# Attention accumulation of odd head pairs: from GpSimd to VectorE

## What was changed

The adds into `ctx_sb` of the odd steps j, which GpSimd did, are done by VectorE like those of the even steps. The waits stay as they are written.

```diff
         last["u_free"] = tp
-        eng = "V" if j % 2 == 0 else "G"
+        eng = "V"
         if j == 0:
             tg = plan.op(eng, lambda g, buf=buf: g.tensor_copy(
                 out=ctx_sb.ap(), in_=buf.ap()),
```

## What the kernel has to compute

```python
qkv = jnp.einsum('nlck,cki->nlci', xc, Wqkv) + bqkv
q, k, v = jnp.split(qkv, 3, axis=-1)
scores = jnp.einsum('nlcd,nled->nldce', q, k) / Kk ** 0.5
attn = jax.nn.softmax(scores, axis=-1)
ctx = jnp.einsum('nldcm,nlcd->nldm', attn, v)
...
out = jnp.einsum('nlck,ko->nlco', ctx, Wout) + bout
...
x = x + layernorm(attn(layernorm(x)))
x = x + layernorm(ffn(layernorm(x)))   # silu(gate) * up, then down; hidden 8192
```

## Where the time went without the edit

| what | value |
|---|---|
| time, median of 3 runs | 6895.86 us (6891.2 to 7073.42) |
| the profiled execution | 6886.33 us, span of the slowest core 6884.8 us |
| busy: TensorE, VectorE, ScalarE, GpSimd | 46%, 46%, 30%, 15% of the span |
| chain that ended last: VectorE, TensorE, ScalarE, GpSimd | 28%, 22%, 13%, 9% |
| granted TensorE clock, mean of each core | 0.802 to 0.805 |

### One profiled run, no edit

The page is one execution under the profiler, slowest core; times in us unless marked ns, Lnnn a source line. Parts: engine busy times, 40 slices in busy tenths (PEclk is TensorE's granted clock), DMA queues, the critical chain, the costliest instruction groups (busy, mean ns, idle before and its releaser), DMA issues.

```text
span 6884.8 us, 47352 instructions; the slowest of 8 cores (6859.8 to 6884.8 us)
## 1 busy us (share of the span) xinstructions
PE 3168.0 (46%) x15285; PEld 1479.9 (21%) x15536; DVE 3144.7 (46%) x3552; ACT 2054.5 (30%) x2953; POOL 1044.0 (15%) x162
## 2 busy tenths in 40 slices
PE   0000010110107685862186958503859675069994
PEld 0000000000003332330033333201323332034441
DVE  0000026556555655656565556465656564721112
ACT  0000022332333434432244344323443433222110
POOL 0000002122221211212111212111212121200000
PEclk9999999655558797976597979756979797579997
DMA  9999940000004142321132323202313221134432
GB/s 114 111 110 110 111 51 0 6 6 0 6 0 129 68 135 71 126 77 43 33 136 74 135 74 125 66 30 61 131 62 132 84 97 61 34 110 144 156 141 88
DMA packets 177940, 558.92 MB, mean 81 GB/s; under 512 B 49568, under 2 KB 65952, under 8 KB 174496
## 3 DMA queue, kind: packets, MB, share of 16 engines
q1 hardware_dynamic: 171840, 444.69, 19.0%
q0 software_dynamic: 5856, 111.18, 14.3%
HBM read 641.83 MB, written 125.83 MB: 112 GB/s over the span
## 4 chain that ended last, share of the span: by engine, by line
DVE 28%; PE 22%; another core or an unknown queue 14%; ACT 13%; POOL 9%; issue 8%; DMA 5%; DVEq 1%; ACTq 0%; SPq 0%; POOLq 0%
PE dps L415 9%; POOL ctx_sb L330 9%; DVE es_sb L321 5%; PE gps L353 5%; PE ups L363 5%; DVE zs_sb L741 4%; DVE es_sb L726 4%; DVE zs_sb L735 4%; DMA x2s_sb<-x2h 3%; ACT es_sb L763 3%; DMA wd_sb<-wdc 3%; DVE xn_sb L793 2%; ACT kd_sb L262 2%; DVE x2scr L524 1%
## 5 line engine op out<-in xcount | busy, mean ns | idle before, releaser
L330 POOL TENSOR_TENSOR ctx_sb<-ctx_sb,es_sb 128x4096 bf16<-128x4096 bf16 x128 | 1027.1, 8024 | 4556.0 <-DVE es_sb L321 4556.0
L353 PE MATMUL gps<-xn_sb,wg_sb 128*128 128x512 bf16 x4008 | 976.9, 397 | 184.5 <-DVE gated_sb L388 145.4
L415 PE MATMUL dps<-gated_sb,wd_sb 128*128 128x512 bf16 x4013 | 912.3, 382 | 83.6 <-DMA wd_sb<-wdc 42.8
L763 ACT ACTIVATE es_sb<-es_sb 128x4096 bf16<-128x4096 bf16 x256 | 922.0, 3601 | 23.1 <-DVE es_sb L726 23.1
L363 PE MATMUL ups<-xn_sb,wu_sb 128*128 128x512 bf16 x4016 | 920.4, 379 | 4.2
L249 PE MATMUL mps<-xn_sb,wqkv_sb 128*128 128x128 bf16 x512 | 72.4, 302 | 1757.9 <-DVE xn_sb L793 1706.7
L726 DVE TENSOR_TENSOR es_sb<-q_sb,kd_sb 128x4096 bf16<-128x4096 bf16 x256 | 585.2, 2287 | 479.8 <-POOL ctx_sb L330 475.6
L752 ACT ACTIVATE rz_sb<-zf_sb 128x128 bf16<-128x128 bf16 x256 | 79.1, 309 | 2218.4 <-DVE zf_sb L745 2218.4
L202 DVE TENSOR_SCALAR st_sb<-mps 1x128 f32<-1x128 f32 x48 | 13.4, 278 | 1437.6 <-PE mps L189 1437.6
L321 DVE TENSOR_TENSOR es_sb<-es_sb,u_sb 128x4096 bf16<-128x4096 bf16 x256 | 586.8, 2292 | 28.3 <-DVE u_sb L312 2.3
L353 PEld LDWEIGHTS gps<-xn_sb,wg_sb 128*128 128x128 bf16 x4096 | 409.2, 101 | 723.0 <-issue 295.3
(11 more groups left out here) (85 smaller groups left out, 2406.9 us busy)
## 6 DMA issues: line engine op xcount, KB each, us to landing
wg_sb<-wgc SPq DMA_DIRECT2D x256, 512.0 KB, 3.6
wu_sb<-wuc SPq DMA_DIRECT2D x256, 512.0 KB, 3.6
wd_sb<-wdc SPq DMA_DIRECT2D x256, 512.0 KB, 3.3
wgc<-wgH POOLq DMA_DIRECT2D x4, 8192.0 KB, 432.9
wuc<-wuH POOLq DMA_DIRECT2D x4, 8192.0 KB, 508.3
wdc<-wdH POOLq DMA_DIRECT2D x4, 8192.0 KB, 583.6
x2s_sb<-x2h SPq DMA_DIRECT2D x128, 128.0 KB, 2.4
yT<-outs_sb SPq DMA_DIRECT2D x64, 256.0 KB, 3.0
```

What stands on the lines that cost most here:

```text
L330: tg = plan.op(eng, lambda g, buf=buf: g.tensor_add(out=ctx_sb.ap(), in0=ctx_sb.ap(), in1=buf.ap()), deps=[tp, last[f"ctxadd_{c}_{j - 1}"] ...
L353: return tn.matmul(out=gps[pb].ap(), lhsT=wg_sb[pb].ap()[:, ft * 128:(ft + 1) * 128], rhs=xn2_sb.ap()[:, ft * W:(ft + 1) * W], start=(ft = ...
L415: return tn.matmul(out=dps[pb].ap(), lhsT=wd_sb[wb].ap()[:, sh * 128:(sh + 1) * 128], rhs=gated_sb.ap()[:, ht * W:(ht + 1) * W], start=(ht ...
L763: ta = plan.op("A", lambda a, buf=buf: a.activation(out=buf.ap(), in_=buf.ap(), func=AF.Exp, scale=0.125), deps=[last[f"s_{c}_{j}"]], inc="A")
```

## Timing with the edit

Faster: a run takes 5.9% less time than it did.

The kernel after takes 6490.11 us where the kernel before takes 6895.86 us: the ratio is 0.9411, with a 95% interval of 0.9398 to 0.9424, so about 406 us or 5.9% faster. The prediction had 6650 us (6560 to 6740): the direction was right, the gain was 1.66 times the 245 us that it added up. Now and then an execution of any kernel, of before as of after, is some per cent longer because one or both dies run at a lower clock; the ratio and the times of the experiments leave these out, while the two times above are medians that count them too (without them 6890.4 and 6488.3 us, 402 us apart).

What follows compares the result with a forecast made beforehand. It took the chain of head pairs through VectorE, ScalarE and VectorE as the bound, each product awaiting the accumulation two heads back. Terms: -160 - 75 - 55 + 38 + 7 = -245 us, giving 6650 us, range 6560 to 6740.

Steps and rivals of the forecast that it cites:

- The waits for GpSimd vanish: At L726, VectorE's product waits for GpSimd's accumulation two heads back; the change can remove these 475.6 us of waiting.
- the four chunks without FFN work: First four chunks, no FFN work filling the gap: some 5.7 us saved at each of 28 odd heads, 160 us.
- the gate/up iterations: FFN interleaved: the new VectorE add fits an earlier gap, saving about 1.6 us some 48 times, 75 us.
- the one of the down projections: Remaining waits, mostly beside the down projections: long, but TensorE's own work lies close behind, so only 55 us gained.
- The last head's add becomes a loss of 38 us at the chunk ends: Chunk ends: the add now precedes the next chunk's normalisation on VectorE, 16 x 2.4 = 38 us lost.
- Adds that nothing waited for cost about 7 us: Odd adds that never waited: moving them to VectorE loses about 7 us.
- The way to the other side: Mixed stage: VectorE limits everywhere, 128 adds cost 307 us, only 228 us return: 6975 us; within 2% had chance 0.08.

## Looking back

### Why the gain was right in direction and too small in size

**The main cause.** An add on GpSimd takes 7.9 us, the same add on VectorE 2.3 us, and most of VectorE's work here cannot run beside it: while GpSimd adds, VectorE's instructions with both inputs in SBUF stand still, whether or not they need its result. So an add on GpSimd cost VectorE up to the whole of GpSimd's time; beside gate/up work, whose products read one input from PSUM and ran on, it cost less, and beside the down projections most of what was taken back went into waiting for TensorE. With 32 additional GpSimd adds that nothing used, the kernel after grew by 245 us, 7.65 us for each; with the dependency on GpSimd's add taken away in the first four chunks by two more buffers, the kernel before gained only 19 of the 228 us that VectorE had waited there. The change took away 475.6 us of waiting and 203 us of stretched instructions, and put in 293 us of adds: 385 us net, against 396 us between the two profiled executions and 406 us between the medians; all other idle time of VectorE together fell by only 6 us.

**The waits for GpSimd vanish.** Right, and nearly right in size. The prediction counted 160 us in the four chunks without FFN work, 75 us in the gate/up iterations and 55 us beside the down projections, 290 us in all. With only these adds moved (and three that nothing had waited for) the kernel took 6639.4 us against 6888.6 us, a gain of 249 us. In the first chunks an odd step, from its multiply to the next, now takes 11.5 us in place of 17.2, as forecast; by the profiled execution of that kernel these chunks gave 159 of the 160 us. The gate/up steps gave about 85 us where 75 were counted (45 odd ones, with waits of 1.3 to 3.8 us). The term that came out too large is the one of the down projections: the prediction rightly said that TensorE's work lies close behind the waits there, 162 us in all, but counted 55 us of gain, and those steps became only about 21 us shorter, 34 us less. In them VectorE now waits for ScalarE's reciprocal, which stands behind a copy that waits for TensorE's down projection; over chunks 4 to 15 this wait grew from 197.5 to 261.5 us in the kernel with the whole change. The rest of the shortfall of about 41 us is within the scatter of two executions.

**The last head's add becomes a loss of 38 us at the chunk ends.** Wrong, and the largest error. The step behind it was that this add ran hidden on GpSimd while VectorE normalised the next chunk's input, so that moving it could only add 2.4 us in each chunk. Nothing was hidden: the second instruction of that normalisation took 8.74 us in place of 1.23 in 15 of 16 chunks, because it stood until GpSimd was through. With the last head's add alone on VectorE the kernel took 6817.4 us against 6897.9 us, 80 us faster. The term was off by some 118 us.

**Adds that nothing waited for cost about 7 us.** Wrong for the same reason. Besides the last heads' there are fifteen odd adds for which no product waited, and the prediction took them as free on GpSimd. Twelve of them stand before pieces of the final normalisation, where a subtraction of 0.43 us stood for 7.94 us. With these twelve alone on VectorE the kernel took 6832.3 us against 6897.9 us, 66 us faster: off by some 73 us.

**The sum.** The predicted sum with the three corrections is -245 - 118 - 73 + 41 = -395 us, the total of the three partial runs; the whole change gave 406 us. The prediction read the column of idle time and not the durations. The profile counts an instruction that stands for another engine as busy, and so the 203 us stood in it as work of VectorE: its mean of 8272 ns for an instruction on 2,048 elements, beside 2292 ns for one on 4,096, was the sign that was missed.

**The way to the other side.** The prediction's rival had VectorE as the limit of the whole mixed stage, with all adds paid and only the first chunks' waits won, at 6975 us. Its premise did not hold in the gate/up steps: the 45 adds moved there are 103 us of work, and VectorE's wait before the FFN product shrank by 107 us in the same steps. It also left out the time that GpSimd held VectorE.

The Trainium skill has this rule on the page "SBUF — State Buffer", section "Who interferes with whom": a VectorE instruction with two SBUF inputs contends with a GpSimd instruction that reads SBUF, and whichever comes first holds the shared port while the other blocks in full. The trace agrees in both directions: 8.74 us in place of 1.23 for VectorE behind GpSimd, 10.02 us in place of 7.93 for GpSimd behind VectorE.

### What to carry to other kernels

Before work is put on GpSimd to relieve VectorE, or taken back from it, look beside each GpSimd instruction for VectorE instructions whose duration is far above that of others of their shape: split the groups by shape and compare the median and the longest with the shortest. Time that VectorE stood for GpSimd was booked as busy, on the instruction that came next, so the list of waits alone gave only 70% of the time for which GpSimd held VectorE here (476 of 679 us). More buffers took the wait on data away, but since the engines exclude one another here, 231 us of waits became 216 us of longer instructions, and only 19 us were won.

### What the runs showed of the hardware

Not every VectorE instruction was held. Those of the gate/up product, which read one input from PSUM (L383 and L388), took 0.69 us within a GpSimd add as well as without one; the longest of all 256 of either was 0.69 us, in both kernels. Of the VectorE instructions that started within one of GpSimd's 128 adds in the kernel before, 174 read one input from PSUM, and all of them took their usual 0.69 us; 27 had both inputs in SBUF, and all of them took 7.94 or 8.74 us in place of 0.43 or 1.23. In the gate/up iterations GpSimd's add ran beside VectorE's products, and only 1.3 to 3.8 us of waiting were left at its end.

The instruction that VectorE started right after the multiply that released GpSimd went free: L789, the first instruction of the normalisation, started 0.23 us ahead of GpSimd's recorded start and ran its usual 1.22 us, as the product did (2.29 us) when the kernel before was given four buffers; the one after it carried the whole delay. Which line looked slow hung on this order: when GpSimd was given adds that nothing used, behind VectorE's own add, it was the first instruction of the normalisation and not the second (8.93 us in place of 1.22).

GpSimd's add of two bf16 operands of 4,096 elements per partition took 7.93 us in the median, VectorE's 2.29 us, a ratio of 3.5. The kernel before, with the shortest, median and longest in ns:

```profile
L330 POOL TENSOR_TENSOR ctx_sb<-ctx_sb,es_sb x128: 7896/7933/8757, 994.3 to 6034.4; 128x4096 bf16<-128x4096 bf16 x128
L330 DVE TENSOR_TENSOR ctx_sb<-ctx_sb,es_sb x112: 2291/2292/2294, 1011.4 to 6025.3; 128x4096 bf16<-128x4096 bf16 x112
```

The Trainium skill's "GPSIMD Engine Reference", section "4.1 Engine selection", puts GpSimd at about two times slower for operations with two inputs; for these operands the measurement decides.
